# Expert rows padded to half tiles: 72 tiles, the first eight of two experts each, in place of 79 full ones

## Chip, cores and metric

One core of a Trainium2 chip runs the whole program. The metric is the device time of one execution in microseconds (us), the median of the runs; a profiled execution gives the trace.

## What is computed

The input x has 4 x 1024 rows of 256 numbers, the context 4 x 77 rows. First a time-warping alignment of context and normalised rows adds to x. Then comes a layer of experts, the part that the change touches:

```python
x = x + _L0_xattn_ref(ctx_1024, _layernorm(x, axis=-1))
...
weights, idx = _gate(xf, gate_w, gate_b)                 # 2 of 16 experts for each of 4096 rows
combine = (jax.nn.one_hot(idx, E) * weights[..., None]).sum(1)
h1 = jnp.einsum('td,edi->tei', xf, We1) + be1
h3 = jnp.einsum('td,edi->tei', xf, We3) + be3
yo = jnp.einsum('tei,eid->ted', jax.nn.silu(h1) * h3, We2) + be2
y = jnp.einsum('te,ted->td', combine, yo)
z = jax.nn.silu(xf @ ws1 + bs1) * (xf @ ws3 + bs3) @ ws2 + bs2
return (y + z).reshape(shape)
```

Width 256, 128 inner columns for each expert, and two shared experts (z) for all rows.

## The kernel before

Each engine has its own program, written out by hand, and semaphores tie them together. The alignment fills the first half of the time. After it the 4096 rows are routed in four groups of 1024: VectorE picks two experts for each row, PE counts ranks, and POOL scatters each row twice into `slot_rows` in memory, to the place that its expert and rank give (L710). Each expert has its own stretch there; since a tile of 128 rows holds one expert, its last tile is filled up with dummy rows (L552), and the number of tiles is fixed at the worst case, 79. Tiles past the last real one read spare dummy rows (L533).

When the counts are known, VectorE works out the tables (L1844 to L1868): for each tile its expert (`etab`), its first row (`rowf`, `rowtab`) and how many sends each buffer will have seen (`landed`). Small steps that need the result before them go through `link`, which waits for the write. In the same stretch PE works on shared groups: `shared_h(g, m)` (L1186) is the first layer of half m of group g, ScalarE applies silu (L894), VectorE multiplies (`shared_act_half(g, m)`, L1593), PE's `shared_z(g)` (L1208) is the second layer and VectorE's `shared_add(g)` (L1607) adds it to x. Each `shared_h` of a later group waits for the product of the same half of the group before (`act_ready`), as it writes the same PSUM. Six of eight groups are done ahead of the tile loop; SyncE issues the sixteen fills and then the broadcast of the biases be2 into `b2` (L555).

The tile loop (`pipeline`, L312) runs on all engines, one tile a step. SyncE loads `xs` (L561). PE transposes the tile two steps ahead (L1287), computes the first layer of the tile with the expert's weights as the stationary side (L1297) and the second layer of the tile two steps back (L1307). ScalarE and VectorE copy the weights of the tile to come (L952, L1892) and ScalarE the transposed rows (L955); ScalarE applies silu (L962), VectorE multiplies (L1904) and adds b2 to the result (L1884), POOL scatters it to `results` (L726, `send`). Behind the loop SyncE waits until every real tile has landed (L585), then loads the results of four groups (L588), and after PE's last tile the other four. ScalarE and VectorE weight and add them (L973, L1918, L1922) while PE does the shared groups 6 and 7; the last one also adds results by diagonal matrices `diag` that POOL has made ahead of the loop (L717). SyncE stores out (L598).

```python
SLOT_TILES = (2 * TOK + E * (P - 1)) // P
...
def pipeline(eng, step):
    for c in range(-2, 15):
        step(0, c)
    with eng.Fori(1, LOOPS + 1) as i:
        for c in range(7, 15):
            step(i, c)
    for c in range(8 * LOOPS + 15, SLOT_TILES + 3):
        step(0, c)
```

## Time and profile before

| | us |
|---|---|
| median of 3 runs (lowest, highest) | 391.86 (391.11, 395.42) |
| the profiled execution | 390.49 |
| its span, on the one core | 388.7 |
| PE busy in the span | 329.2 |
| VectorE, ScalarE, POOL busy | 294.4, 214.6, 178.8 |

The span runs from the first to the last instruction; the execution's time has a little more around it. In the rows below, PE is the matrix engine, DVE VectorE, ACT ScalarE, and SPq the queue of SyncE's transfers; L with a number is a line of the kernel before. A float32 matmul makes two records, a transpose or a bf16 matmul one. A record's duration holds the time in the pipe, so the distance from one start to the next is what counts in a row of records.

### The profile page before, as it was taken

How to read it: one execution, taken by the hardware profiler on the slowest of the kernel's cores; microseconds unless marked ns; L12 is line 12 of the kernel's file. 1: busy time of each engine (PE TensorE's matmuls, PEld its weight loads, DVE VectorE, ACT ScalarE, POOL GpSimd, SP SyncE). 2: the span in 40 equal slices, each digit the busy share in tenths (PEclk: the TensorE clock that was granted, in tenths of full speed). 3: DMA queues.
4: the chain of work that ended last, by engine and by line, in shares of the span. 5: the costliest groups of instructions: out<-in, count | busy, mean ns of one | idle time of the engine just before them, and what ended most of it. 6: DMA issues, size and time to landing. Idle time of an engine off the chain costs nothing.

```text
span 388.7 us, 10731 instructions
## 1 busy us (share of the span) xinstructions
PE 329.2 (85%) x2767; PEld 255.3 (66%) x2768; DVE 294.4 (76%) x1318; ACT 214.6 (55%) x586; POOL 178.8 (46%) x274
## 2 busy tenths in 40 slices
PE   4993098997108869899999989999999999999995
PEld 4682095996004535455545559999999999997464
DVE  3796899999981898789888236776777776776886
ACT  2576456665001787877631126666666666661980
POOL 8400010000000027777776763777787778778000
PEclk9999565555558999999999999999999999999999
DMA  8720479969031002323337965555555445546996
GB/s 251 239 65 3 112 212 300 323 112 220 31 82 46 3 21 105 110 96 110 108 135 232 268 205 138 174 166 169 171 169 159 151 130 168 146 130 263 415 382 239
DMA packets 48805, 63.74 MB, mean 164 GB/s; under 512 B 10550, under 2 KB 40572, under 8 KB 47743
## 3 DMA queue, kind: packets, MB, share of 16 engines
q1 hardware_dynamic: 41679, 46.30, 40.4%
q0 software_dynamic: 6864, 16.86, 12.2%
q8 instruction: 18, 0.29, 0.4%
q10 hardware_dynamic: 224, 0.12, 0.2%
q14 instruction: 20, 0.16, 0.2%
HBM read 34.94 MB, written 30.28 MB: 168 GB/s over the span
## 4 chain that ended last, share of the span: by engine, by line
PE 47%; DVE 27%; ACT 10%; DMA 7%; issue 4%; POOL 2%; ACTq 1%; SPq 1%; DVEq 0%; POOLq 0%
PE psT L1297 9%; PE psC L1297 9%; PE psT L1307 8%; PE psT L1186 8%; PE psD L1287 4%; ACT back L973 3%; DVE V L1562 2%; DVE R L1487 2%; DMA back<-results 2%; POOL slot_rows L710 2%; PE psD L1157 2%; DMA xk<-in_x 2%; DVE F L1485 2%; DVE mask L1556 2%; DVE M L1493 2%
## 5 line engine op out<-in xcount | busy, mean ns | idle before, releaser
L710 POOL DMA_INDIRECT slot_rows<-stage,slot x64 | 62.1, 971 | 29.7 <-issue 17.4
L1186 PE MATMUL psT<-x2T,sw 128*128 128x512 f32 x128 | 57.7, 593 | 0.5 <-DVE silu L1593 0.5
L726 POOL DMA_INDIRECT results<-ys_near,idx x40 | 39.3, 983 | 22.1 <-POOL quiet L733 12.0
L1307 PE MATMUL psT<-w,hgT 128*128 x158 | 47.2, 382 | 0.6 <-DVE ys_far L1884 0.6
L726 POOL DMA_INDIRECT results<-ys_far,idx x39 | 38.4, 985 | 10.8 <-POOL quiet L733 10.8
L1297 PE MATMUL psT<-xsT,w_now 128*128 128x128 f32 x320 | 42.3, 275 | 0.0
L1297 PE MATMUL psC<-xsT,w_now 128*128 128x128 f32 x312 | 41.2, 275 | 0.0
L1186 PEld LDWEIGHTS psT<-x2T,sw 128*128 128x128 f32 x128 | 23.3, 190 | 24.1 <-issue 22.7
L1297 PEld LDWEIGHTS psT<-xsT,w_now 128*128 128x128 f32 x320 | 38.9, 192 | 0.1
L1297 PEld LDWEIGHTS psC<-xsT,w_now 128*128 128x128 f32 x312 | 38.0, 192 | 0.1
L952 ACT ACTIVATE w_now<-w 128x256 f32 x79 | 32.4, 411 | 6.3 <-issue 6.0
L682 POOL IOTA tile_no<- 128x79 f32 x1 | 0.2, 216 | 71.5 <-PE psT L1127 71.5
L955 ACT ACTIVATE xsT<-psD 128x256 f32<-128x256 f32 x79 | 29.3, 371 | 4.3 <-PE psD L1287 4.3
L1287 PE MATMUL psD<-ident,xs 128*128 128x128 f32 x158 | 30.2, 273 | 1.6 <-DMA xs<-slot_rows 1.4
L1892 DVE COPY w_now<-w 128x256 f32 x79 | 26.0, 331 | 6.2 <-PE psC L1297 5.7
L1904 DVE SCALAR_TENSOR_TENSOR hgT<-psT,w,sg 128x128 f32<-128x128 f32 x40 | 14.0, 351 | 20.8 <-ACT sg L962 20.7
L1287 PEld LDWEIGHTS psD<-ident,xs 128*128 128x128 f32 x158 | 22.0, 141 | 9.8 <-issue 1.5
L962 ACT ACTIVATE sg<-psT,w 128x128 f32<-128x128 f32 x40 | 14.7, 368 | 23.7 <-PE psT L1297 21.9
L1084 PEld LDWEIGHTS psD<-gwT,xT 128*128 128x128 f32 x128 | 25.7, 307 | 0.0
L1084 PE MATMUL psD<-gwT,xT 128*128 128x16 f32 x128 | 25.1, 347 | 0.0
L1307 PEld LDWEIGHTS psT<-w,hgT 128*128 128x128 f32 x158 | 24.0, 192 | 1.3 <-issue 1.3
L894 ACT ACTIVATE silu<-psT,sb 128x512 f32<-128x512 f32 x16 | 10.6, 682 | 25.6 <-PE psT L1186 25.5
(320 smaller groups left out, 769.6 us busy)
## 6 DMA issues: line engine op xcount, KB each, us to landing
xs<-slot_rows SPq DMA_DIRECT2D x79, 129.0 KB
back<-results SPq DMA_DIRECT2D x8, 1024.0 KB, 11.8
slot_rows<-fill SPq DMA_DIRECT2D x32, 129.0 KB, 4.7
xk<-in_x SPq DMA_DIRECT2D x4, 1024.0 KB, 10.5
out<-xk SPq DMA_DIRECT2D x7, 512.0 KB, 9.2
w<-in_L_ffn_We SPq DMA_DIRECT2D x1, 2048.0 KB, 12.9
b<-in_L_ffn_be SPq DMA_DIRECT2D x1, 2048.0 KB, 12.2
slot_rows<-stage,slot POOLq DMA_INDIRECT x64
```

What stands on the lines that cost most here:

```text
L710: pool.indirect_dma_start(out=slot_rows, out_offset=bass.IndirectOffsetOnAxis(ap=slot[:, w, T:T + 1], axis=0), in_=stage[:, T, :], in_offs ...
L726: pool.indirect_dma_start(out=results, out_offset=bass.IndirectOffsetOnAxis(ap=idx[:, u:u + 1], axis=0), in_=ys(u), in_offset=None, bounds ...
L952: act.activation(w_now[:, (c + 2) % 4, 1, :], w13f[:, bass.ds(E * WD + e, 2 * I)], ACT.Copy).then_inc(w_act, 1)
L955: act.activation(xsT[:, (c + 2) % 4, :, :].rearrange("p c t -> p (c t)"), psX[c % 2], ACT.Copy).then_inc(xT_copied, 1)
L962: act.activation(sg[:, c % 2, :], psH[c % 4][:, 0:P], ACT.Silu, bias=w13f[:, bass.ds(e + D, 1)]).then_inc(silu_done, 1)
L1084: mm = pe.matmul(psL[:, 4 * n + k, :], xT[:, n % 2, c, k, :], gwT[:, c, :], start=(c == 0), stop=(c == KC - 1))
L1186: mm = pe.matmul(psT[m][w][:, :, :].rearrange("p a b -> p (a b)"), (sw1, sw3)[w][:, c, m * P:(m + 1) * P], x2T[:, g, c, :], start=(c == 0) ...
L1287: mm = pe.transpose(psX[r % 2][:, k * P:(k + 1) * P], xs[:, r % 8, k * P:(k + 1) * P], ident[:, :])
L1297: mm = pe.matmul(psH[c % 4][:, lo:lo + P], w_now[:, c % 4, k, lo:lo + I], xsT[:, c % 4, k, :], start=(k == 0), stop=(k == KC - 1))
L1307: pe.matmul(psY[c % 2], hgT[:, (c - 2) % 4, :], w2f[:, bass.ds(e, D)], start=True, stop=True).then_inc(y_done, 1)
L1892: dve.tensor_copy(w_now[:, (c + 2) % 4, 0, :], w13f[:, bass.ds(e, 2 * I)]).then_inc(w_dve, 1)
L1904: dve.scalar_tensor_tensor(out=hgT[:, c % 4, :], in0=psH[c % 4][:, P:2 * P], scalar=w13f[:, bass.ds(e + D + 1, 1)], in1=sg[:, c % 2, :], o ...
```

## The change

Each expert's rows are now filled up to a multiple of 64. An expert with an odd number of halves has one left over; the left halves of two experts share a tile. Up to eight such mixed tiles come first, then the full ones: 72 in all. Where there are fewer than sixteen left halves, the rest of the first eight tiles hold two halves of one expert, and go the same way.

In a mixed tile the two halves need different weights and biases. So the first layer is turned round: each half's 64 rows are the stationary side, and the 256 columns of its expert's weights stream; the biases come by a small matmul with a 0/1 matrix (`half_of`) and three bf16 parts of be1, be3 and be2 (`parts_b`). The product, which now has rows where hidden columns should be, is transposed by PE and copied by ScalarE. SyncE loads the nine bias parts, VectorE splits them. POOL copies the second-layer weights of the lower halves. VectorE's tables have more steps. POOL's `diag` moves behind its last send, and VectorE's `shared_add(5)` ahead of the first `combine`.

```diff
-SLOT_TILES = (2 * TOK + E * (P - 1)) // P
-SPARE_TILES = 16
+HALF_ROWS = P // 2
+HALVES = (2 * TOK + E * (HALF_ROWS - 1)) // HALF_ROWS
+SLOT_TILES = (HALVES + 1) // 2
+SPARE_TILES = SLOT_TILES - 2 * TOK // P
+MIX = E // 2
+SPLIT_ROWS = 2 * QUAD + E
...
+    STATIC = 23
+    LOOPS = (SLOT_TILES - STATIC - 3) // 8
 
     def silu_half(g):
         return (g if g < 6 else g + 1) % 2
 
     def pipeline(eng, step):
-        for c in range(-2, 15):
+        for c in range(-2, STATIC):
             step(0, c)
-        with eng.Fori(1, LOOPS + 1) as i:
+        with eng.Fori(2, LOOPS + 2) as i:
             for c in range(7, 15):
                 step(i, c)
-        for c in range(8 * LOOPS + 15, SLOT_TILES + 3):
+        for c in range(8 * LOOPS + STATIC, SLOT_TILES + 3):
             step(0, c)
+
+    def mixed(i, c):
+        return isinstance(i, int) and 0 <= 8 * i + c < MIX
+
+    def xs_count(i, c):
+        return 16 * (i + c // 8 + 2)
...
-                sp.dma_start(slot_rows[bass.ds(at, P), :], fill[:, :]).then_inc(filled, 16)
+                sp.dma_start(slot_rows[bass.ds(at, HALF_ROWS), :], fill[0:HALF_ROWS, :]).then_inc(filled, 16)
 
             sp.wait_ge(h_ready, 2 * 4)
             sp.dma_start(b2[:, :, 0:D], be2.partition_broadcast(P)).then_inc(biases_loaded, 16)
+
+            sp.wait_ge(parts_zeroed, 1)
+            for part in range(3):
+                rows = slice(QUAD * part, QUAD * part + E)
+                for lo, b in ((0, be1), (P, be3), (2 * P, be2)):
+                    sp.dma_start(parts_f[rows, lo:lo + b.shape[1]], b).then_inc(parts_loaded, 16)
+
+            def load_halves(t):
+                if t % 2 == 0:
+                    sp.reg_load([sp_row[(2 * t + k) % 8] for k in range(4)],
+                                half_rows[0:1, t:t + 2, :].rearrange("p t j -> p (t j)"))
+                for j in range(2):
+                    at = sp.snap(sp_row[(2 * t + j) % 8], min_val=0, max_val=E * RG + SPARE_TILES * P - HALF_ROWS)
+                    sp.dma_start(xs[HALF_ROWS * j:HALF_ROWS * j + HALF_ROWS, t, :],
+                                 slot_rows[bass.ds(at, HALF_ROWS), :]).then_inc(xs_loaded[t], 16)
...
-            for u in range(8):
-                load_slots(0, u)
+            for t in range(MIX):
+                load_halves(t)
...
+            pool_expert = [pool.alloc_register(f"pool_expert{u}") for u in range(8)]
             pool.wait_ge(etab_ready, 1)
-            for w in range(2):
-                for u in range(4):
-                    ins = pool.tensor_scalar(diag[:, w, u, :], ident[:, :], wt[:, w, TILES - 4 + u:TILES - 3 + u], None,
-                                             ALU.mult)
-            ins.then_inc(diag_ready, 1)
+            pool.wait_ge(expert_weights_loaded, 112)
+            for t in range(MIX):
+                if t % 4 == 0:
+                    load_four(pool, pool_expert, etab, 0, t)
+                e = expert(pool, pool_expert, t)
+                pool.tensor_copy(w2_now[:, t, :], w2f[:, bass.ds(e, D)]).then_inc(lower_copied, 1)
...
+            for w in range(2):
+                for u in range(4):
+                    ins = pool.tensor_scalar(diag[:, w, u, :], ident[:, :], wt[:, w, TILES - 4 + u:TILES - 3 + u], None,
+                                             ALU.mult)
+            ins.then_inc(diag_ready, 1)
...
+                    if mixed(i, c):
+                        act.activation(sg[:, c % 2, :], psH[c % 4][:, 0:P], ACT.Silu).then_inc(silu_done, 1)
+                    else:
+                        act.activation(sg[:, c % 2, :], psH[c % 4][:, 0:P], ACT.Silu,
+                                       bias=w13f[:, bass.ds(e + D, 1)]).then_inc(silu_done, 1)
+                if mixed(i, c - 1):
+                    act.wait_ge(product_turned, q)
+                    if not head(i, c - 5):
+                        act.wait_ge(y_done, q - 4)
+                    act.activation(hgT[:, (c - 1) % 4, :], psG2[(c - 1) % 4], ACT.Copy).then_inc(product_copied, 1)
...
+            upper, lower = slice(0, HALF_ROWS), slice(HALF_ROWS, P)
+
+            def add_biases(out_, t, lo):
+                for j, rows in enumerate((upper, lower)):
+                    pe.matmul(out_[rows, :], half_of[0:SPLIT_ROWS, t, j, :], parts_b[0:SPLIT_ROWS, lo:lo + 2 * P],
+                              start=True, stop=False)
+
+            def first_layer_of_halves(t):
+                add_biases(psH[t % 4], t, 0)
+                e = expert(pe, pe_expert, t)
+                for k in range(KC):
+                    pe.matmul(psH[t % 4][upper, :], xsT[:, t % 4, k, upper],
+                              w13f[:, bass.ds(k * E * WD + e, 2 * I)], start=False, stop=(k == KC - 1))
+                    mm = pe.matmul(psH[t % 4][lower, :], xsT[:, t % 4, k, lower], w_now[:, t % 4, k, :],
+                                   start=False, stop=(k == KC - 1))
+                mm.then_inc(h_done, 1)
+
+            def second_layer_of_halves(t):
+                add_biases(psY[t % 2], t, 2 * P)
+                e = expert(pe, pe_expert, t)
+                pe.matmul(psY[t % 2][upper, :], hgT[:, t % 4, upper], w2f[:, bass.ds(e, D)], start=False, stop=True)
+                pe.matmul(psY[t % 2][lower, :], hgT[:, t % 4, lower], w2_now[:, t, :],
+                          start=False, stop=True).then_inc(y_done, 1)
...
+                if mixed(i, c - 1):
+                    pe.wait_ge(product_ready, q)
+                    pe.transpose(psG2[(c - 1) % 4], sg[:, (c - 1) % 2, :], ident[:, :]).then_inc(product_turned, 1)
...
+            dve.wait_ge(gathered, TILES)
+            dve.memset(parts_f[0:SPLIT_ROWS, :], 0.0).then_inc(parts_zeroed, 1)
             dve.wait_ge(counted, 1)
...
+            settled(fulls[:, 0:E], te[:, :], -0.5, 0.5)
...
+            dve.tensor_copy(rowtab[:, MIX:], rowf[:, MIX:]).then_inc(etab_ready, 1)
...
             dve.tensor_scalar(landed[:, :], te[:, 0:8], -ROUND, 16.0, ALU.add, ALU.mult).then_inc(landed_ready, 1)
-            for g in range(TILES // GT, EARLY + AHEAD):
+            dve.tensor_scalar(half_of[0:SPLIT_ROWS, :, :, :].rearrange("p t j r -> p (t j) r"),
+                              of_left[0:SPLIT_ROWS, 1, :, :].rearrange("p t j -> p (t j)").unsqueeze(2).to_broadcast(
+                                  [SPLIT_ROWS, 2 * MIX, HALF_ROWS]),
+                              own_e[0:SPLIT_ROWS, :], None, ALU.is_equal)
+            shared_act_half(TILES // GT, 0)
+            dve.wait_ge(parts_loaded, 16 * 9)
+            link(dve.tensor_copy(parts_b[0:SPLIT_ROWS, :], parts_f[0:SPLIT_ROWS, :]))
+            link(dve.tensor_tensor(parts_f[0:SPLIT_ROWS, :], parts_f[0:SPLIT_ROWS, :], parts_b[0:SPLIT_ROWS, :],
+                                   ALU.subtract))
+            mid, last_rows = slice(QUAD, QUAD + E), slice(2 * QUAD, 2 * QUAD + E)
+            start(dve.tensor_copy(parts_b[mid, :], parts_f[mid, :]))
+            link(dve.tensor_copy(parts_b[last_rows, :], parts_f[last_rows, :]))
+            shared_act_half(TILES // GT, 1)
+            link(dve.tensor_tensor(parts_f[last_rows, :], parts_f[last_rows, :], parts_b[last_rows, :], ALU.subtract))
+            dve.tensor_copy(parts_b[last_rows, :], parts_f[last_rows, :]).then_inc(halves_ready, 1)
+            shared_add(TILES // GT - 1)
+            for g in range(TILES // GT + 1, EARLY + AHEAD):
...
+                    if mixed(i, r):
+                        dve.tensor_copy(ys(r), psY[r % 2]).then_inc(y_read, 1)
+                    else:
+                        dve.tensor_tensor(ys(r), psY[r % 2], b2f[:, bass.ds(e, D)], ALU.add).then_inc(y_read, 1)
...
             dve.wait_ge(z_used, 10)
+            shared_add(5)
             combine(0, 0)
             combine(0, 1)
-            shared_add(5)
```

On SyncE, ahead of the tile loop, the rows before are the last fill (L552), the load of `b2` (L555) and the first loads of xs, with the wait for the tables and scatters on the register load ahead of them:

```order
L551 ISA
L552 DMA slot_rows<-fill_75 128x258
L555 DMA b2_173<-in_L0_ffn_be2 128x16x256 [waits h_ready]
L302 TENSOR_LOAD rowtab_164 [waits scattered0,filled,scattered1,spare_filled,etab_ready]
L560 ISA
L561 DMA xs_174<-slot_rows 128x258
L560 ISA
L561 DMA xs_174<-slot_rows 128x258
```

The rows now (L595 is the fill, L598 `b2`, L604 the parts of the biases, L612 a half of xs):

```order
L595 DMA slot_rows<-fill_75 64x258
L598 DMA b2_196<-in_L0_ffn_be2 128x16x256 [waits h_ready]
L604 DMA parts_f_173<-in_L0_ffn_be1 16x128 [waits parts_zeroed]
L604 DMA parts_f_173<-in_L0_ffn_be3 16x128
...
L604 DMA parts_f_173<-in_L0_ffn_be3 16x128
L604 DMA parts_f_173<-in_L0_ffn_be2 16x256
L608 TENSOR_LOAD half_rows_177 [waits scattered0,filled,scattered1,spare_filled,etab_ready]
L611 ISA
L612 DMA xs_197<-slot_rows 64x258
```

Nine loads of parts, three rounds of be1, be3 and be2, stand between `b2` and xs, and each xs tile has two loads.

On VectorE, at the end of the tables, before: the last table step, then both products of group 4 (L1593 `shared_act_half`), the adds of group 3 (L1607) and the products of group 5.

```order
L1867 TENSOR_SCALAR te_151<-te_151 128x8 [waits dve_step]
L1868 TENSOR_SCALAR landed_85<-te_151 128x8 [waits dve_step]
L1593 SCALAR_TENSOR_TENSOR silu_171<-psT01,sb3_72,silu_171 128x512 [waits silu_ready]
L1593 SCALAR_TENSOR_TENSOR silu_171<-psT11,sb3_72,silu_171 128x512 [waits silu_ready]
L1607 TENSOR_TENSOR xk_64<-psC0,xk_64 128x2x256 [waits z_ready]
L1607 TENSOR_TENSOR xk_64<-psC1,xk_64 128x2x256 [waits z_ready]
L1593 SCALAR_TENSOR_TENSOR silu_171<-psT01,sb3_72,silu_171 128x512 [waits silu_ready]
```

Now (L2037 fills `half_of`, L1714 is `shared_act_half`, L2043 to L2051 split the bias parts, L1728 is `shared_add`):

```order
L2036 TENSOR_SCALAR landed_85<-te_151 128x8 [waits dve_step]
L2037 TENSOR_SCALAR half_of_175<-of_left_164,own_e_176 80x1024
L1714 SCALAR_TENSOR_TENSOR silu_194<-psT01,sb3_72,silu_194 128x512 [waits silu_ready]
L2043 CAST parts_b_174<-parts_f_173 80x512 [waits parts_loaded]
L2044 TENSOR_TENSOR parts_f_173<-parts_f_173,parts_b_174 80x512 [waits dve_step]
L2047 CAST parts_b_174<-parts_f_173 16x512 [waits dve_step]
L2048 CAST parts_b_174<-parts_f_173 16x512
L1714 SCALAR_TENSOR_TENSOR silu_194<-psT11,sb3_72,silu_194 128x512 [waits silu_ready,dve_step]
L2050 TENSOR_TENSOR parts_f_173<-parts_f_173,parts_b_174 16x512
L2051 CAST parts_b_174<-parts_f_173 16x512 [waits dve_step]
L1728 TENSOR_TENSOR xk_64<-psC0,xk_64 128x2x256 [waits z_ready]
L1728 TENSOR_TENSOR xk_64<-psC1,xk_64 128x2x256 [waits z_ready]
```

Between the two products of group 4 stand a wait for the loads of the parts and four steps on them; two more stand ahead of the adds of group 3.

On PE, one step of the loop before: two transposes (L1287), the first layer (L1297, four matmuls), the second layer of an earlier tile (L1307).

```order
L1287 MATMUL psD1<-ident_49,xs_174 128x128 [waits xT_copied,xs_loaded7]
L1287 MATMUL psD1<-ident_49,xs_174 128x128
L1297 MATMUL psT01<-xsT_175,w_now_166 128x128 [waits w_dve,gated,w_act,xT_copied]
L1297 MATMUL psT01<-xsT_175,w_now_166 128x128 x3
L1307 ISA [waits y_read,gated]
L1307 MATMUL psT11<-w2_66,hgT_163 128x256
```

In a mixed tile now, behind the same two transposes and two bias matmuls (L1363): first layer of upper and lower half in turn (L1370, L1372), biases and second layer (L1379, L1380), and the product's transpose (L1429).

```order
L334 ISA
L1370 MATMUL psC0<-w13_65,xsT_198 64x256
L1372 MATMUL psC0<-w_now_189,xsT_198 64x256
L1370 ISA
L1370 MATMUL psC0<-w13_65,xsT_198 64x256
L1372 MATMUL psC0<-w_now_189,xsT_198 64x256
L1363 MATMUL psT10<-parts_b_174,half_of_175 64x256 [waits lower_copied,y_read,product_copied]
L1363 MATMUL psT10<-parts_b_174,half_of_175 64x256
L334 ISA
L1379 MATMUL psT10<-w2_66,hgT_186 64x256
L1380 MATMUL psT10<-w2_now_172,hgT_186 64x256
L1429 MATMUL psT01<-ident_49,sg_185 128x128 [waits product_ready]
```

Four matmuls of 128 columns have become four of 256 with 64 stationary columns; one of 256 has become two, and five matmuls are new.

## Rows read from the trace of the kernel before

**Rows 1.** The page's slices: PE's busy tenths in 40 slices of the span.

```profile
PE   4993098997108869899999989999999999999995
```

**Rows 2.** The chain that ended last, in order of time: start us, us, what.

```profile
229.81 2.27 DMA xs<-slot_rows
...
341.55 0.89 PE psC L1297 x8
343.10 0.89 PE psT L1297 x8
...
349.48 2.46 DMA results<-ys_near,idx
```

**Rows 3.** Timeline of PE ahead of the loop: start us, us, engine, line, what.

```profile
218.89 7.03 PE L1186 MATMUL psT<-x2T,sw 128*128 128x512 f32 x16
...
228.80 1.03 PE L1208 MATMUL psC<-sw,silu 128*128 128x256 f32 x4
...
232.49 1.06 PE L1297 MATMUL psT<-xsT,w_now 128*128 128x128 f32 x8
```

**Rows 4.** Timeline of VectorE ahead of the loop.

```profile
200.11 0.17 DVE L1849 TENSOR_SCALAR te<-te 128x16 f32<-128x16 f32 x1
...
215.90 0.75 DVE L1593 SCALAR_TENSOR_TENSOR silu<-psT,sb,silu 128x512 f32<-128x512 f32 x1 [2.68 <-ACT silu L894]
...
229.86 0.69 DVE L1607 TENSOR_TENSOR xk<-psC,xk 128x512 f32<-128x512 f32 x1 [1.26 <-PE psC L1208]
230.69 0.70 DVE L1892 COPY w_now<-w 128x256 f32 x3
```

**Rows 5.** Timeline of PE where pieces narrower than 128 weight columns stand.

```profile
26.80 1.34 PE L1048 MATMUL psD<-ctxT,xT 128*32 128x77 f32 x64
...
123.13 0.27 PE L1126 MATMUL psT<-identb,maskU 128*64 128x128 bf16 x1
...
123.24 0.28 PE L1126 MATMUL psT<-identb,maskU 128*64 128x128 bf16 x1
...
126.72 0.54 PE L1147 MATMUL psC<-ctx_parts,maskT 110*32 110x273 bf16 x12
...
127.55 0.54 PE L1147 MATMUL psC<-ctx_parts,maskT 110*32 110x273 bf16 x12
127.91 0.53 PE L1147 MATMUL psD<-ctx_parts,maskT 110*32 110x273 bf16 x12
```

**Rows 6.** Timeline of POOL: products of diag; a send near the loop's end.

```profile
225.30 4.68 POOL L717 TENSOR_SCALAR diag<-ident,wt 128x128 f32<-128x128 f32 x8
...
352.60 0.98 POOL L726 DMA_INDIRECT results<-ys_near,idx  x1 [0.17 <-POOL quiet L733]
```

**Rows 7.** Timeline of SyncE's queue ahead of the loop.

```profile
200.51 14.74 SPq L552 DMA_DIRECT2D slot_rows<-fill  x16
215.30 0.43 SPq L555 DMA_DIRECT2D b<-in_L_ffn_be  x1
```

**Rows 8.** Landing times: b2; first out store (359 to 361 us); back loads (L588).

```profile
b<-in_L_ffn_be SPq DMA_DIRECT2D x1, 2048.0 KB, 12.2
...
out<-xk SPq DMA_DIRECT2D x1, 512.0 KB, 16.4
...
DMA to landing us min/median/max: 5.0/11.8/19.1
```

**Rows 9.** Stretches: us, length, busy PE PEld DVE ACT POOL, PEclk, DMA share, GB/s.

```profile
32.80:37.40 4.60, 0.00 (x0) 0.00 (x0) 3.81 (x8) 2.73 (x4) 0.00 (x0) 1.00 0.00 0
37.40:42.00 4.60, 0.00 (x0) 0.00 (x0) 4.50 (x8) 3.44 (x4) 0.00 (x0) 0.50 0.22 57
115.70:119.30 3.60, 3.60 (x9) 1.25 (x10) 0.00 (x0) 0.00 (x0) 0.00 (x0) 0.50 0.28 79
119.30:121.00 1.70, 1.70 (x8) 0.58 (x6) 0.00 (x0) 0.00 (x0) 0.00 (x0) 1.00 0.40 86
```

**Rows 10.** Timeline of ScalarE behind the loop.

```profile
359.55 3.30 ACT L973 ACTIVATE back<-back,wt 128x256 f32<-128x256 f32 x8 [6.22 <-DMA back<-results]
```

187 lines of the change are left out of this document (141 added, 46 removed).

## Prediction

> **What bounds the kernel now.** I read the slices of the page first. PE's digits are near 9 from about 150 us to the end and lower before [rows 1], so the expert part of the program, where the change sits, lives on PE time. The chain of waits says the same: in the tile loop it holds nothing but PE, one first layer after another, 1.55 us apart [rows 2], and it enters the loop through the landing of the first xs tile. One period is the sum of PE's records: eight records of 128 columns for the first layer take 0.89 us [rows 2], 0.111 us each, so the second layer (two records of 256 columns) is 0.445 and the two transposes 0.22: 1.555. There is no room in a period for a wait, and none for more PE work.
>
> Ahead of the loop I looked at what PE does while routing ends. It runs the shared groups 3 to 5; the halves of group 5 start at 218.89, its z ends near 229.7, and the first expert layer starts at 232.49 [rows 3]. So PE is filled almost up to the loop, and whatever delays group 5 delays the loop. VectorE stands between: PE's second half of group 5 needs the product that VectorE writes from 215.90 [rows 4].
>
> **What goes: seven tiles.** 79 become 72, at one period each: 7 x 1.55 = -10.8 us. All else has to be paid from that.
>
> **What eight mixed tiles cost on PE.** A mixed tile turns its first layer round: rows become the weights, 64 for each half, and 256 columns stream. The order rows show four bias matmuls, four float32 matmuls in the first layer, two in the second, and one more transpose. One after another that is 4 x 0.11 + 6 x 0.445 + 3 x 0.11 = 3.4 us. If the upper and the lower half, which use different weight columns and different output rows, run side by side, the first two terms halve: 1.56 + 0.33 = 1.9 us. The nearest rows are the two places where pieces of 32 weight columns alternate. 64 float32 records of 77 columns (0.067 us each at the rate above, 4.3 us in all) take 1.34, and twelve records of 273 columns take 0.36 from start to start [rows 5]: more than three at once. With 64 columns the trace has only the mask's transposes, a pair every 0.11 us [rows 5], which is what two would take one after another (128 of 273 columns of 0.12 us, twice); but there 110 weight columns are loaded for 128 streamed, against 64 for 256 here, so the loads may be what paces them. I take side by side.
>
> The change of shape has a price as well. Where twelve 32-column records and four of those transposes alternate, one round takes 0.83 us [rows 5], 126.72 to 127.55, and the parts alone 0.36 + 0.22. The remaining 0.25 us are two changes of shape, and a mixed tile also has two. So a mixed tile takes 2.14 us, 0.59 more than a period, and eight cost +4.7 us; bounds are +2.7 (changes free) and +17 (halves one after another). The Trainium skill (TensorEngine Tiling (Array Packing), section Tiling Modes) says that changing the tiling mode drains the engine, which speaks against this change; the trace agrees, with its 0.25 us a round. With the drain the whole sum below is +6.2, without it +4.2.
>
> ScalarE gets one more copy a mixed tile and VectorE loses its bias addends; both stay below 2.1 us a tile, so they hide behind PE. POOL's eight weight copies follow its last scatter, where eight half-width products took 4.68 us [rows 6]; twice that ends near 235, ahead of the first second layer, so they cost nothing, and if the loop began at its old time the first copy alone would be needed, near 226.5. The moved diag products, 4.68 us, come after the last send and are wanted only by the last shared group, over 15 us later: nothing.
>
> **What the tables and bias parts cost ahead of the loop.** VectorE's table chain grows from 23 instructions to 57. Small linked steps come 0.2 us apart (each 0.17 long [rows 4]), the 256-element ones 0.45; with the memset of 0.4 I add up 6.2 us, which puts the first product of group 4 at 218.6. PE wants it at 218.89 [rows 3]. Up to there the chain just fits.
>
> Behind it stands the new wait, for nine small loads that SyncE issues behind b2. SyncE's sixteen fills take 14.74 us because of their issue, not their size, so halving them moves nothing; b2 goes out at 215.30 now [rows 7] and at 215.7 with the memset, and needs 12.2 us to land [rows 8]. What does a small transfer do behind a large one on that queue? At the end of the trace the first out store, issued at 360.41, lands after 16.4 us, at 376.8; the eight back loads ahead of it, the last issued at 356.6, land up to 19.1 us after issue, at 375.7 [rows 8]. It waited for all of them. So the parts land behind b2: 215.7 + 12.2 + 0.5 = 228.4.
>
> Queued behind that wait on VectorE are the cast (512 elements, about 0.5 by the 0.70 of three 256-element copies), the subtraction (0.7, as the 512-element add), two casts (0.8) and then the product PE is waiting for (0.75) [rows 4]: 2.75 us, so 231.2. PE has finished the first half of group 5 at 222.3 and stands idle for 8.9 us. Earlier in the trace PE stopped at 32.8 and its granted clock was 1.00 up to 37.4 and 0.50 from there; working again from 115.7 it got 0.50 for 3.6 us and then 1.00 [rows 9]. I therefore add half of 3.6 us, 1.8, for the lower of the two levels. The rest of PE's filling is 7.4 us (222.3 to 229.7), then VectorE adds (0.69) and copies the first weights [rows 4], 1.3 with the hand-over: 231.2 + 7.4 + 1.8 + 1.3 = 241.7, where 232.49 stood. That is +9.2 us. The bounds are +2.9, if the parts pass b2 (issued by 220.2, landed 2.2 us later, product at 225.2 instead of 222.3), and +11, if they land 2 us later still.
>
> **What the tail gives back.** The first back loads wait for the last tile that holds rows. In the chain that is the send at 349.48, which lands 2.46 us later [rows 2]; six more sends follow, so 73 tiles hold rows. Counting the router's choices of the reference on these inputs gives the same 73, and with halves 135 halves, eleven of them single: 68 tiles of 72. Then only three empty tiles follow the last full one instead of six. The send that stood fourth from the end began at 352.60 [rows 6], so measured from the loop's end the back loads start 3.1 us later. ScalarE scales from 359.55 [rows 10], as the second load lands, without a break, and VectorE and the last shared groups follow it. +3.1 us; bounds 0 and +3.5.
>
> **Sum.** -10.8 + 4.7 + 9.2 + 3.1 = +6.2 us. The profiled execution took 390.49 us (span 388.7), so 396.7 by it; the median of the three runs is 391.86, which would make it 398.1. I take the middle, 397.4.
>
> **Rivals.** (1) The parts don't wait for b2. For it: they are small, nine loads of 16 rows of at most 1 KB behind b2's 2048 KB. Against it: the store's 16.4 us. Then -10.8 + 4.7 + 2.9 + 3.1 = -0.1, not slower than before: 391 us. The point that decides is the landing of the parts: up to about 222.3 the change is no loss, and each us after that costs one, the clock another 1.8 in all. The Trainium skill (DMA: Bandwidth & Descriptors, section Queues, rings and completion order) says that descriptors are taken in ring order but that completion is not first in, first out per issuing engine, and warns against reading one transfer's semaphore for another's; the store's row shows no overtaking. (2) The halves don't overlap: the mask transposes' 0.11 us speak for it, the 32-column rows against. Mixed tiles then take 3.65 us, +16.8 in place of 4.7: 409 us. (3) The stall comes, but its edges are softer: the granted clock stays up and the tail's 3.1 is half hidden by the store queue: +2.9, 394 us.
>
> **How the numbers follow.** Forecast 0.58, rival 1 0.18, rival 2 0.12, rival 3 0.12. About what a measurement can tell here is 1%, 3.9 us. The forecast's own range is 394 to 401, and a tenth of it lies within 1%; with rival 2 that makes slower 0.63. Rival 1, centred on no change with some 2 us to either side and the mode changes' 2 us below it, gives 0.10 to faster and the rest to same; rival 3 goes to same: 0.27. The range runs from 389.5 to 407: it takes in rivals 1 and 3 and leaves out most of rival 2.
>
> **What would show it.** Right: b2's issue near 215.7, VectorE idle on a DMA of parts until about 228, PE idle from 222 to 231 and a granted clock of 0.5 behind it, a first expert layer near 241.7, mixed tiles about 2.1 us apart, then 1.55, back loads some 3 us after the last first layer. Wrong: parts landed before 223; mixed tiles 3.6 us apart or under 1.7; ScalarE and not PE as the releaser in the mixed tiles.

## The result, and the profile after

The changed kernel took 403.46 us (median of four runs, 402.03 to 405.11), the kernel before 392.74 us beside it: 1.027 times as long, 95% interval 1.022 to 1.032, +10.7 us. A second group of runs on another chip gave 403.98 us against 394.61 us, 1.023 (1.017 to 1.029). The forecast was 397.4 us, from a sum of +6.2: the right direction, a little over half the size (and less than half of the +14.6 us between the two traces below). The profiled execution took 405.11 us, its span is 403.3 us; that of before was 390.49 and 388.7.

I read the two traces at four marks. The first is the first expert layer. PE's timeline of the changed kernel ahead of the loop (start us, us, engine, line, what; in brackets the idle time before and who ended it), which answers to [rows 3]:

```profile
221.06 3.60 PE L1266 MATMUL psT<-x2T,sw 128*128 128x512 f32 x8
236.63 6.60 PE L1266 MATMUL psT<-x2T,sw 128*128 128x512 f32 x8 [11.98 <-DVE silu L1714]
...
246.98 0.60 PE L1391 MATMUL psD<-ident,xs 128*128 128x128 f32 x4
...
248.54 0.30 PE L1363 MATMUL psT<-parts_b,half_of 80*64 80x256 bf16 x2 [0.21 <-DVE w_now L2079]
```

The second half of group 5 (eight matmuls) waits 11.98 us for VectorE's product, then takes 6.60 us where the first half took 3.60, and the first expert layer starts at 248.54 in place of 232.49 [rows 3]: 16.1 us later, where +9.2 was forecast. VectorE stands at the wait for the parts, and SyncE's queue shows when they were sent for (timelines of VectorE and of SyncE's queue; they answer to [rows 4] and [rows 7]):

```profile
219.86 0.74 DVE L1714 SCALAR_TENSOR_TENSOR silu<-psT,sb,silu 128x512 f32<-128x512 f32 x1
233.75 0.42 DVE L2043 CAST parts_b<-parts_f 80x512 bf16<-80x512 f32 x1 [13.15 <-DMA parts_f<-in_L_ffn_be]
...
235.83 0.75 DVE L1714 SCALAR_TENSOR_TENSOR silu<-psT,sb,silu 128x512 f32<-128x512 f32 x1
```

```profile
203.59 16.83 SPq L595 DMA_DIRECT2D slot_rows<-fill  x16
220.47 0.58 SPq L598 DMA_DIRECT2D b<-in_L_ffn_be  x1
221.10 6.99 SPq L604 DMA_DIRECT2D parts_f<-in_L_ffn_be  x9
234.03 1.96 SPq L612 DMA_DIRECT2D xs<-slot_rows  x3
```

The loads of the parts are issued from 221.10 and seen by VectorE at 233.75, 1.8 us behind the landing of b2 (220.47 + 11.5, its time to landing on the page of the profile). The chain that ended last (start, us, what) now runs through that queue, and holds one issue of 3.09 us there, the first behind b2:

```profile
221.10 3.09 SPq L604
...
227.64 6.09 DMA parts_f<-in_L_ffn_be
```

Two stretches show the clock behind the stall (stretch, length, busy us of PE, PEld, VectorE, ScalarE and POOL, granted clock, DMA share, GB/s): 0.54 of full speed, the lower of the two levels for nearly all of it, then full speed. They answer to [rows 9].

```profile
236.60:243.00 6.40, 6.37 (x8) 2.62 (x9) 3.05 (x5) 0.00 (x0) 0.00 (x0) 0.54 0.35 91
243.00:247.00 4.00, 4.00 (x22) 3.17 (x21) 1.45 (x2) 1.10 (x2) 0.00 (x0) 1.00 0.34 89
```

The second mark is the last first layer. In the kernel before it stood here (PE's timeline):

```profile
351.77 1.05 PE L1297 MATMUL psC<-xsT,w_now 128*128 128x128 f32 x8
```

In the changed kernel it stands at 362.08. From the first expert layer to the last first layer it was 351.77 - 232.49 = 119.3 us and is 362.08 - 248.54 = 113.5: -5.7, forecast -10.8 + 4.7 = -6.1. Two mixed tiles of PE's timeline (the bias matmuls that begin a tile's first layer; one pair of upper and lower record):

```profile
251.63 0.30 PE L1363 MATMUL psC<-parts_b,half_of 80*64 80x256 bf16 x2
251.77 0.38 PE L1370 MATMUL psC<-w,xsT 128*64 x1
251.77 0.38 PE L1372 MATMUL psC<-w_now,xsT 128*64 128x256 f32 x1
...
253.75 0.30 PE L1363 MATMUL psC<-parts_b,half_of 80*64 80x256 bf16 x2
```

They are 2.12 us apart, and both halves' records start together. The third mark is the send that the fetched results wait for (below: the deciding send), the fourth ScalarE's first scaling of what was fetched. PE, POOL, the chain and ScalarE of the changed kernel, which answer to [rows 2, 6, 10]:

```profile
362.08 1.05 PE L1408 MATMUL psC<-xsT,w_now 128*128 128x128 f32 x8
```

```profile
362.89 0.97 POOL L790 DMA_INDIRECT results<-ys_near,idx  x1 [0.16 <-POOL quiet L797]
```

```profile
362.89 3.20 DMA results<-ys_near,idx
...
366.67 7.12 DMA back<-results
```

```profile
373.82 3.30 ACT L1053 ACTIVATE back<-back,wt 128x256 f32<-128x256 f32 x8 [10.19 <-DMA back<-results]
```

That send was 351.77 - 349.48 = 2.3 us ahead of the last first layer and is now 0.8 behind it: +3.1, as forecast. Its rows land after 3.20 us in place of 2.46, so ScalarE starts 11.7 us behind the last first layer in place of 7.8, +4.0. From there to the end of the span it is 29.5 us and was 29.2. The sum of the marks is 16.1 - 5.7 + 4.0 + 0.3 = +14.7, against 403.3 - 388.7 = +14.6. A single pair of executions is not the median: in the second profile of the changed kernel the span is 401.1, and 1.8 of the difference lies ahead of the first expert layer.

### The profile page after: what moved, and what is told of

It reads as the page before. It is cut to its first block, busy times and chain, and to the rows that moved or that the text cites. A ratio compares the mean times of both kernels' runs of the same rounds, so it can differ in the third digit from the quotient of the medians.

```text
span 403.3 us, 10389 instructions
## 1 busy us (share of the span) xinstructions
PE 329.7 (82%) x2739; PEld 246.2 (61%) x2740; DVE 295.3 (73%) x1331; ACT 209.0 (52%) x573; POOL 172.6 (43%) x270
## 3 DMA queue, kind: packets, MB, share of 16 engines
q0 software_dynamic: 6528, 16.86, 11.5%
## 4 chain that ended last, share of the span: by engine, by line
PE 48%; DVE 22%; DMA 9%; ACT 8%; SPq 6%; issue 4%; POOL 1%; ACTq 1%; DVEq 0%; POOLq 0%
PE psT L1266 8%; PE psT L1408 7%; PE psC L1408 6%; PE psT L1425 6%; PE psD L1391 4%; PE psC L1288 3%; DVE V L1683 2%; SPq L595 2%; DMA back<-results 2%; DMA xk<-in_x 2%; PE psD L1237 2%; DMA raw<-cost_skew 2%; DVE mask L1677 2%; SPq L604 2%; DVE A L1689 2%
## 5 line engine op out<-in xcount | busy, mean ns | idle before, releaser
L1266 PE MATMUL psT<-x2T,sw 128*128 128x512 f32 x128 | 62.7, 633 | 15.4 <-DVE silu L1714 15.4
L790 POOL DMA_INDIRECT results<-ys_near,idx x36 | 35.1, 974 | 39.2 <-PE psC L1372 25.4
L790 POOL DMA_INDIRECT results<-ys_far,idx x36 | 35.1, 976 | 12.6 <-POOL quiet L797 11.7
L1425 PE MATMUL psT<-w,hgT 128*128 x128 | 38.3, 382 | 0.6 <-DVE ys_far L2072 0.6
L1408 PE MATMUL psT<-xsT,w_now 128*128 128x128 f32 x256 | 33.8, 275 | 0.0
L1408 PE MATMUL psC<-xsT,w_now 128*128 128x128 f32 x256 | 33.8, 275 | 0.0
L1408 PEld LDWEIGHTS psC<-xsT,w_now 128*128 128x128 f32 x256 | 31.2, 192 | 0.1
L1408 PEld LDWEIGHTS psT<-xsT,w_now 128*128 128x128 f32 x256 | 31.1, 192 | 0.0
L1288 PE MATMUL psC<-sw,silu 128*128 128x256 f32 x96 | 23.8, 378 | 0.0
L1053 ACT ACTIVATE back<-back,wt 128x256 f32<-128x256 f32 x40 | 16.5, 498 | 10.2 <-DMA back<-results 10.2
## 6 DMA issues: line engine op xcount, KB each, us to landing
w<-in_L_ffn_We SPq DMA_DIRECT2D x1, 2048.0 KB, 12.5
b<-in_L_ffn_be SPq DMA_DIRECT2D x1, 2048.0 KB, 11.5
```

Source lines behind the costliest of these rows:

```text
L790: pool.indirect_dma_start(out=results, out_offset=bass.IndirectOffsetOnAxis(ap=idx[:, u:u + 1], axis=0), in_=ys(u), in_offset=None, bounds ...
L1053: ins = act.activation(back[g][:, T % 4, w, :], back[g][:, T % 4, w, :], ACT.Copy, scale=wt[:, w, T:T + 1])
L1266: mm = pe.matmul(psT[m][w][:, :, :].rearrange("p a b -> p (a b)"), (sw1, sw3)[w][:, c, m * P:(m + 1) * P], x2T[:, g, c, :], start=(c == 0) ...
L1288: mm = pe.matmul(z, silu[:, silu_half(g), m, (2 * j + u) * P:(2 * j + u + 1) * P], sw2[:, m, :], start=False, stop=(g < 7 and m == MS - 1))
L1408: mm = pe.matmul(psH[c % 4][:, lo:lo + P], w_now[:, c % 4, k, lo:lo + I], xsT[:, c % 4, k, :], start=(k == 0), stop=(k == KC - 1))
L1425: pe.matmul(psY[c % 2], hgT[:, (c - 2) % 4, :], w2f[:, bass.ds(e, D)], start=True, stop=True).then_inc(y_done, 1)
```

## The experiments

Each group of runs has its own chip and its own runs of the kernel before, whose median was 394.4, 391.1, 394.6 and 390.7 us in the four groups. The ratios are to those; what is compared across groups is compared by marks in the traces, with the second profile of the changed kernel (span 401.1, first expert layer 246.78) as the one to compare with. The shared groups that PE works on ahead of the loop are called the filler.

**What the waiting VectorE holds up.** In the first run the products and adds of the shared groups stand ahead of the wait:

```diff
+            shared_act_half(TILES // GT, 1)
+            shared_add(TILES // GT - 1)
+            for g in range(TILES // GT + 1, EARLY + AHEAD):
...
             dve.wait_ge(parts_loaded, 16 * 9)
...
-            shared_act_half(TILES // GT, 1)
...
-            shared_add(TILES // GT - 1)
```

> Edit: on VectorE the products of the shared expert's groups 4 and 5 and their adds stand ahead of the wait for the parts, not behind it; SyncE's queue is as it was. Theory A (the loss ahead of the loop is the filler that stands behind the waiting VectorE): the parts still land near 233.7 us, but TensorE does its 7.4 us of filler from 224.7 on, idles at most 5 us before the expert rows arrive at 236, and the first expert layer starts at 237 to 238.5 in place of 248.5; 11 us less than the changed kernel, 392 us, ratio to before 0.995 to 1.005. Rival B (the transfers themselves are late: b2, the scatter and the rows land late whatever VectorE does, and the clock falls): first expert layer at 243 or later, at most 5 us less, ratio 1.014 or more.

Measured: 397.84 us, ratio 1.009 (1.006 to 1.012). The first expert layer is at 238.17, as Theory A had it; the ratio is above Theory A's 1.005, and two rows say where the rest stays. PE's idle time ahead of the expert rows, and in the chain the last scatter, which lands only after 6.29 us beside b2 and the parts (3.85 in the kernel before):

```profile
234.61 0.66 PE L1391 MATMUL psD<-ident,xs 128*128 128x128 f32 x2 [4.68 <-DMA xs<-slot_rows]
```

```profile
224.69 6.29 DMA slot_rows<-stage,slot
...
235.36 2.15 DMA xs<-slot_rows
```

Behind that stop, with a granted clock of 0.54 from 238 to 243, the first three mixed tiles start 2.7 and 2.4 us apart; without it (the changed kernel) they start 1.5 and 1.6 apart. The 8.6 us gained at the mark shrink to 6.6 of the span, 394.5.

**The parts early.** The zeroing moves to where VectorE waits near 185 us, the nine loads ahead of the fills:

```diff
+                if g == TILES // GT - 1:
+                    dve.wait_ge(gathered, TILES)
+                    dve.memset(parts_f[0:SPLIT_ROWS, :], 0.0).then_inc(parts_zeroed, 1)
                 dve.wait_ge(std2_ready, g + 1)
...
+            sp.wait_ge(parts_zeroed, 1)
+            for part in range(3):
...
             sp.wait_ge(fill_rows_ready, 1)
```

> Edit: the zeroing of the parts and their nine loads stand ahead of the sixteen fills (VectorE zeroes near 185 us, SyncE issues near 186 to 191). Theory A: the parts land before 200 us, VectorE no longer waits at 220, TensorE's idle time of 12 us goes, the rest of the filler ends near 232, and the first expert layer waits only for the scattered rows, 235 to 238; 11 to 13 us less than the changed kernel, 391 us, ratio to before 0.99 to 1.0. Rival B (as in the run above): at most 5 us less, ratio 1.014 or more. Rival C (the nine loads cost the same wherever they are put, as they delay the scatter's packets): the scatter ends 3 us or more later than 227.7, and less than 8 us come back.

Measured: 396.20 us, ratio 1.006 (1.002 to 1.010); span 392.4. VectorE no longer waits, the first expert layer is at 236.31, and the scatter's last instruction ends at 225.2, as in the kernel before: Rival C falls. PE is idle for 3.4 us ahead of the rows all the same, so 10.5 us at the mark become 8.7 of the span, and the ratio is above the 0.99 to 1.0 expected.

Both edits in one kernel:

> Both edits at once. Theory A: they cure the same stall, so the time is that of the better one within 1 us, 390 to 392, ratio 0.99 to 1.0. Rival B (two costs that add): the gains add up, to 20 us or more below the changed kernel, or to 10 if each gave 5.

Measured: 396.55 us, ratio 1.004 (1.001 to 1.007), span 391.5, first expert layer at 235.67. The two edits don't add up: it is one stall. The time is that of the better one within 1 us, but not the 390 to 392 expected: 3.2 us to the old 232.49 are left.

**Which of the two in the queue.** Here the parts only change places with b2:

```diff
-            sp.dma_start(b2[:, :, 0:D], be2.partition_broadcast(P)).then_inc(biases_loaded, 16)
             sp.wait_ge(parts_zeroed, 1)
...
+            sp.dma_start(b2[:, :, 0:D], be2.partition_broadcast(P)).then_inc(biases_loaded, 16)
```

> Edit to the changed kernel: the nine loads of the parts stand ahead of b2's load instead of behind it, both still behind the fills. Theory T (the parts wait for b2's 2 MB in the queues): no issue of theirs takes 3.1 us, the last lands 2 to 4 us behind its issue, 225 to 228 us, VectorE's wait falls from 13.1 us to 5 to 8, b2 lands near 235, and the first expert layer is at 236.5 to 240 in place of 246.8; ratio to before 1.002 to 1.010. Rival U (nine small loads take as long by themselves, as they are many short rows beside the scatter): they land at 229 or later, first expert layer at 242 or later, ratio 1.013 or more.

Measured: 396.31 us, ratio 1.016 (1.013 to 1.020). The nine issues (first row: SyncE's instructions of that line, ns min/median/max) and VectorE's wait:

```profile
L601 SPq DMA_DIRECT2D parts_f<-in_L_ffn_be x9: 411/420/569, 218.0 to 221.9; - x9
```

```profile
223.78 0.57 DVE L2043 CAST parts_b<-parts_f 80x512 bf16<-80x512 f32 x1 [5.43 <-DMA parts_f<-in_L_ffn_be]
```

No issue takes 3 us, the parts are there at 223.78, and the wait is 5.43 us instead of 13.1. So it was b2's 2 MB that held them, Theory T. The first expert layer is at 238.40, within the expectation, and the span of 393.8 is 7.3 below the 401.1 of the changed kernel; the ratio is above Theory T's and would fit Rival U's 1.013 or more, whose marks (parts at 229 or later, first expert layer at 242 or later) the rows rule out. A stop of PE of 4.6 us is left, and the half group behind it again takes 6.1 us in place of 3.6 (granted clock 0.59 from 226.9 to 233): this stop cost nearly as much in the clock as that of 12.0 us.

**The tail.** ScalarE's silu and VectorE's product of group 6 go ahead of the first scaling and combining:

```diff
-            scale_rows(1, 0, 1)
             shared_silu_half(6, 0)
-            scale_rows(2, 0, 1)
+            scale_rows(1, 0, 1)
             shared_silu_half(6, 1)
+            scale_rows(2, 0, 1)
...
+            shared_act_half(6, 0)
             combine(0, 0)
             combine(0, 1)
+            shared_act_half(6, 1)
...
```

> Edit: behind the loop ScalarE's silu and VectorE's product of the shared expert's group 6 stand ahead of the first scaling and combining of the fetched results, not behind the second. Theory D (the end hangs on the landing of the fetched results, 29.2 to 29.5 us before the last instruction in both kernels, with ScalarE and VectorE full behind it): TensorE's idle 3.0 us near 376 and its slow 8.7 us piece go, yet the time stays that of the changed kernel within 1.2 us, ratio to before 1.024 to 1.03. Rival E (TensorE's stall and the clock that it loses set the end): 4 us less, ratio 1.017 or below.

Measured: 403.74 us, ratio 1.023 (1.016 to 1.029). PE's idle time in group 6 goes (thirty-two matmuls in one piece), but it comes back further on:

```profile
367.85 13.90 PE L1266 MATMUL psT<-x2T,sw 128*128 128x512 f32 x32
```

```profile
388.28 0.37 PE L1286 MATMUL psC<-bs_rows,onesb 96*128 96x256 bf16 x1 [2.62 <-DVE xk L2126]
```

Theory D holds: from the first expert layer (247.24) to the end it is 153.6 us, against 154.3 in the second profile of the changed kernel. Behind the landing of the fetched results VectorE works to the end almost without a break, and PE's stop is not what sets it. The next run asks the same from the other side, with two empty tiles fewer:

```diff
-SLOT_TILES = (HALVES + 1) // 2
+SLOT_TILES = (HALVES + 1) // 2 - 2
```

> Edit to the changed kernel: 70 tiles in place of 72; the two left out are empty, as 68 hold rows with these data. Theory D (the end hangs on the send of the last tile with rows, and empty tiles behind it only cover the way back): the last first layer is 3.1 us earlier against the first expert layer, the deciding send stands as far from the first expert layer as it did or at most 1.5 us nearer, and the time is that of the changed kernel within 1.5 us, ratio to before 1.021 to 1.03. Rival H (each tile costs its 1.55 us): 3.1 us less, ratio 1.019 or below.

Measured: 402.14 us, ratio 1.030 (1.027 to 1.032). From the first expert layer to the last first layer it is 110.4 us, 3.1 less; to the deciding send it is 358.86 - 245.08 = 113.8, against 114.4 in the changed kernel's first profile. From the first expert layer to the end it is 399.3 - 245.08 = 154.2 us, against 154.3 in the second profile of the changed kernel: two empty tiles, 3.1 us of PE, are worth nothing.

**The mixed tile.** Both matmuls of the upper half stand ahead of both of the lower half:

```diff
                 for k in range(KC):
                     pe.matmul(psH[t % 4][upper, :], xsT[:, t % 4, k, upper],
...
+                for k in range(KC):
                     mm = pe.matmul(psH[t % 4][lower, :], xsT[:, t % 4, k, lower], w_now[:, t % 4, k, :],
```

> Edit to the changed kernel: in the first layer of a mixed tile both matmuls of the upper half stand ahead of both of the lower half, in place of upper, lower, upper, lower. Theory F (the two halves run beside one another only because neighbours in the order use different halves of the columns): only the pair in the middle still meets, the four 0.21 us steps of a tile's first layer become six to eight, a mixed tile comes every 2.5 to 3.0 us in place of 2.12, and the kernel is 3 to 7 us slower than the changed one, ratio to before 1.033 or more. Rival G (a mixed tile's 2.12 us is set by the round trip over ScalarE and VectorE, or TensorE looks further ahead): every 2.1 to 2.2 us, time as the changed kernel, ratio 1.023 to 1.03.

Measured: 404.33 us, ratio 1.035 (1.032 to 1.038), in the group whose kernel before took 391.1; a mixed tile comes every 2.17 us in place of 2.12. PE's records of one first layer of it (L1370 is the upper half, L1373 the lower):

```profile
249.17 0.38 PE L1370 MATMUL psC<-w,xsT 128*64 x1
249.18 0.43 PE L1373 MATMUL psC<-w_now,xsT 128*64 128x256 f32 x1
249.39 0.38 PE L1370 MATMUL psC<-w,xsT 128*64 x1
249.45 0.38 PE L1373 MATMUL psC<-w_now,xsT 128*64 128x256 f32 x1
```

By the ratio this is Theory F, by the rows Rival G, and the rows decide: the lower half's first record starts 0.01 us behind the upper's although two matmuls stand ahead of it, and the eight records of 256 columns still take 0.87 us, so eight mixed tiles account for 8 x 0.05 = 0.4 us. In the same group the run with two tiles fewer stands at 1.030, 2.2 us below; from the first expert layer to the end it is 400.4 - 245.80 = 154.6 us, against 154.3 in the second profile of the changed kernel: the same time.

**What is left ahead of the loop.** On top of both edits ScalarE's queue fetches the lower halves of three tiles:

```diff
-                for j in range(2):
+                for j in range(1 if t < 3 else 2):
...
+            act.wait_ge(scattered[1], 32 * LAG * (TILES // GT))
+            for t in range(3):
...
+                act.dma_start(xs[HALF_ROWS:P, t, :], slot_rows[bass.ds(at, HALF_ROWS), :]).then_inc(xs_loaded[t], 16)
```

> Edit on top of the run with both edits: the lower halves of the first three tiles are fetched by ScalarE's queue, beside SyncE's, after the same waits. Theory I (what is left ahead of the loop, a first expert layer at 235.7 against 232.5, is the six half loads in one queue, 0.65 us each, where three whole ones stood): the third tile's rows land near 232, the first expert layer starts at 232.5 to 233.5, 2.2 to 3.2 us earlier; with the shorter idle time the clock stays up in the first mixed tiles, which gives another 0 to 2 us; ratio to before 0.992 to 0.998. Rival J (the half loads are slow to land, not to issue; the queues share what limits them): first expert layer at 235 or later, ratio as in that run, 1.001 to 1.006.

Measured: 393.57 us, ratio 1.007 (1.004 to 1.010); first expert layer at 236.10. By the mark that is Rival J's, but the second queue does help: everything ahead of 199 us was 1.7 us later in this profile than in the run with both edits (group 3 at 198.71 against 197.03), the rows are fetched from 230.94 in place of 229.03, and PE has the third tile's rows 4.4 us behind that (235.29) in place of 6.0 (235.06). What the queue saves, the late start takes. VectorE's timeline shows another that came last, the splitting of the parts, which that order had put behind the last add; the first weights are copied only after it. It is worth little, as the first expert layer starts 0.8 us behind the third tile's transposes in place of 0.6:

```profile
234.73 0.42 DVE L2068 CAST parts_b<-parts_f 16x512 bf16<-16x512 f32 x1
235.55 0.70 DVE L2091 COPY w_now<-w 128x256 f32 x3 [0.40 <-issue]
```

The same kernel with the last eight sends no longer waiting for a first layer, and with the edit on the tail:

> Edit on top of that: in the last eight tiles GpSimd sends a tile's rows as soon as they are read, without the wait for the first layer four tiles on, and the silu and product of group 6 stand ahead of the scalings as in the run on the tail. Theory K (after the change the deciding send, four tiles from the end, starts 0.8 us after the last first layer because it waits for that layer): the send of tile 68 goes out 1 to 3 us earlier, the fetched results with it, and the time falls by as much; ratio to before 0.984 to 0.993. Rival L (GpSimd's own pace, 1.36 us a send, or TensorE's work behind the loop sets the end): less than 0.8 us, ratio as the run above.

Measured: 393.38 us, ratio 1.007 (1.004 to 1.009). The send of tile 68 starts at 352.30, 0.6 us behind the last first layer, where it was 0.6 without the edit. Rival L: the sends come one behind another, 1.4 to 1.5 us apart.

Next VectorE's products and adds are back behind the splitting, and the rest is kept:

> The parts early, and the lower halves of the first three tiles by ScalarE's queue; VectorE's products and adds stay behind the splitting of the parts. Theory O (the run with both queues gave nothing because VectorE's splitting, put behind the last add, ended at 235 and had become the last to come): the splitting ends near 222, the third tile's rows land near 233, first expert layer at 233 to 234.5, ratio to before 0.993 to 1.0. Rival J (the half loads land late on any queue): first expert layer at 235.5 or later, ratio 1.002 or more.

Measured: 394.56 us, ratio 0.999 (0.996 to 1.002). The splitting ends at 223.7 and no longer comes last. From the scatter's landing to the third tile's landing it is 230.66 to 235.60, 4.9 us, against 228.46 to 235.06, 6.6, with one queue; so the issues were part of it. But the first expert layer is at 236.21, 2 us later than Theory O had it: everything ahead of 199 us was 1.5 us later than in the run with both edits, and the scatter landed 0.6 us slower. The ratio is Theory O's, the mark Rival J's; less the 2.1 us that came from ahead of it, the mark too would be in Theory O's range, but not for its reason: with the splitting out of the way the mark is where it was in the run before (236.10).

**Run-to-run.** The changed kernel again, in this group:

> The changed kernel once more, unaltered, to be set beside the runs of this call. Theory M (the 2.2 us by which everything ahead of 197 us was late in its first profile are one stretch of half clock at 163.8 us that comes and goes): the piece at 163.8 runs at full clock, the first expert layer is at 246 to 247 and the span 400 to 401.5; ratio to before 1.022 to 1.03. Rival N (the changed tables move something ahead of the loop for good): first expert layer at 248 to 249, span 403.

Measured: 403.98 us, ratio 1.023, span 401.1. The piece at half clock near 164 us is gone, the first expert layer is at 246.78 and the span in the range: Theory M by its marks. In the first profile of the changed kernel the piece was this (PE's timeline):

```profile
163.82 1.74 PE L1288 MATMUL psT<-sw,silu 128*128 128x256 f32 x4
...
165.57 1.91 PE L1288 MATMUL psT<-sw,silu 128*128 128x256 f32 x4
```

The next four start at 167.45; in the second profile the same eight take from 164.42 to 166.37. So the piece is 1.7 of the 2.2 us and not all of them. The sixteen matmuls of group 3 start at 197.23 in the kernel before, at 199.41 in the first profile of the changed one, at 198.35 in the second, and between 196.9 and 199.9 in the profiles of these runs, whatever was changed behind them. The stall itself is as in the first profile:

```profile
235.55 5.92 PE L1266 MATMUL psT<-x2T,sw 128*128 128x512 f32 x8 [11.95 <-DVE silu L1714]
```

**Keeping the clock.** Fourteen matmuls whose result nobody reads stand between the filler and the first expert rows:

```diff
             pe.wait_ge(act_ready, 2 * (EARLY + AHEAD))
+            warm_up(14)
             pipeline(pe, pe_step_of)
```

> On top of that, fourteen matmuls of 512 columns whose result nobody reads stand on TensorE between the filler and the first expert rows (it computes nothing else than the run above). Theory P (after 3 us of idle time the first two mixed tiles run at half clock and take about 1.3 us more each): the clock stays up, the first two mixed tiles come 2.1 to 2.3 us apart, 2 to 3 us less than the run above, ratio 0.986 to 0.994. Rival Q (the clock falls all the same, or the matmuls delay the rows' transposes): within 1 us of the run above.

Measured: 392.62 us, ratio 0.994 (0.991 to 0.997). The stretch of the first expert layers without them (first fence) and with them (second):

```profile
233.80:239.00 5.20, 4.52 (x20) 2.09 (x22) 0.48 (x3) 2.65 (x8) 0.00 (x0) 0.53 0.49 114
```

```profile
234.00:238.00 4.00, 3.17 (x25) 1.72 (x26) 0.54 (x3) 2.59 (x9) 0.00 (x0) 1.00 0.47 117
```

Granted 0.53 there, 1.00 here; the first two mixed tiles start 1.5 us apart in place of 2.7 (the 2.1 to 2.3 expected are the distance of later ones). Theory P, 2.0 us of the span.

**The fills.** Registers four at a time:

```diff
-                sp.reg_load(sp_row[e % 4], fill_row[0:1, e:e + 1])
+                if e % 4 == 0:
+                    sp.reg_load([sp_row[(e + k) % 8] for k in range(4)], fill_row[0:1, e:e + 4])
```

> On top of that, the rows of the fills are loaded into registers four at a time in place of one at a time. Theory R (the one-by-one loads of registers hold SyncE 0.3 to 0.5 us a fill, so b2's 2 MB start late and share the engines with the last scatter): sixteen fills take 10 to 12 us in place of 16 to 17, b2 lands 4 to 5 us earlier, the last scatter lands in 3 us in place of 4.3 to 5, and the first expert layer comes 1 to 2 us earlier; ratio 0.982 to 0.991. Rival S (the scatter's landing does not depend on b2): no difference above 0.5 us.

Measured: 390.58 us, ratio 0.989 (0.985 to 0.993), the lowest ratio of all. The fills:

```profile
202.05 13.12 SPq L602 DMA_DIRECT2D slot_rows<-fill  x16
```

13.1 us in place of 16.2, not the 10 to 12 expected. The rows are fetched from 229.3 in place of 231.5, which is 3.5 us behind the start of the last scatter in place of 4.8: against Rival S, the scatter lands sooner where b2 went out sooner. The first expert layer is at 235.43 in place of 236.12, 0.7 us earlier and not the 1 to 2 of Theory R. With eight of the useless matmuls:

> The last version with eight of the matmuls that nobody reads in place of fourteen (it computes nothing else than that version). Theory V (fourteen end 0.2 to 1.5 us behind the arrival of the first rows and hold them up): first expert layer 0.5 to 1.5 us earlier, clock still up, ratio 0.983 to 0.990. Rival W (the rows come no earlier, or the clock falls in the gap of 1 to 2 us that is left): same time or up to 2 us more, ratio 0.988 or above.

Measured: 389.89 us, ratio 0.999 (0.996 to 1.001), the first expert layer at 235.30 with everything ahead of it 1.2 us later than in the run above, as the half-clock piece near 164 us is there again. Its ratio is Rival W's; its mark, 5.3 us behind the first fetch of rows in place of 6.1, is Theory V's. In microseconds the last two versions are the same, and the kernel before was 394.6 beside the one and 390.7 beside the other. The version with fourteen is 13.4 us below the changed kernel, which ran beside it; the one with eight had none beside it, and by the ratios it is 9 to 11 us below. That they beat the kernel before by more than a measurement tells apart is not settled.

## Why the prediction was right and wrong

**The loop: right.** Mixed tiles are 2.12 us apart where 2.14 was worked out, then 1.55. Upper and lower records start within 0.01 us of each other, each pair 0.21 us behind the last, so rival 2 is out; and the run in another order shows that the order of the code is not what brings them together. The Trainium skill (TensorEngine Tiling (Array Packing), section Tiling Modes) says that tiles of the array operate independently and can load weights and multiply in parallel. The trace agrees, with 0.86 and 0.87 us for eight records of 256 columns in the two orders. What a change of shape costs by itself was not run: the pieces side by side add up to 1.9, so 2.12 leaves some 0.2 us for the two changes that the forecast put at 0.25.

**The tail: right in kind, a little low.** +3.1 us to the deciding send, measured +3.1; its landing took 0.7 us more, so ScalarE's first scaling came 4.0 us later behind the last first layer (3.7 in the second profile), above the bound of 3.5. Four empty tiles follow the last one with rows (the sends after 362.89), where the forecast says three; the send at 352.60 that it measured from has four behind it too, so its 3.1 does not suffer. The runs on the tail show that the end hangs on the fetched results and that empty tiles behind the last full one cost nothing, so of the seven tiles saved only the five with rows were ever worth 1.55 us each.

**Ahead of the loop: right in kind, too small; this is the term that failed.** The parts do wait for b2, as the changed places show, and rival 1 is out. The Trainium skill (DMA: Bandwidth & Descriptors, section Queues, rings and completion order) says that completion is not first in, first out per issuing engine. The trace agrees in part (the nine loads of the parts in the changed kernel, L604):

```profile
DMA to landing us min/median/max: 5.9/6.7/10.3
```

As the trace counts landings, the first of the nine, issued at 221.10, was there after 10.3 us at 231.4, ahead of b2 at 232.0. But VectorE waits for the ninth, and that one landed 1.8 us behind b2.

The term was +9.2 and measured +16.1 in one profile and +14.3 in the other. In the first profile the forecast's mark of 241.7 was missed by 6.8 us. b2 went out 4.8 us later than the 215.7 of the forecast. Of these, 2.2 us were already lost at 199 us (1.7 in the half-clock piece that comes and goes), 0.1 is what the zeroing took beyond the 0.4 of the forecast, 0.4 lies between the table of the fills' rows and the first fill (202.32 to 203.59, before 199.62 to 200.51), and 2.1 is the step of the forecast that failed by most: "SyncE's sixteen fills take 14.74 us because of their issue, not their size, so halving them moves nothing". It moved them to 16.83. One fill's issue, in the kernel before and in the changed one (SyncE's instructions of that line, ns min/median/max):

```profile
L552 SPq DMA_DIRECT2D slot_rows<-fill x16: 332/332/925, 200.5 to 214.9; - x16
```

```profile
L595 SPq DMA_DIRECT2D slot_rows<-fill x16: 473/474/1340, 203.6 to 219.9; - x16
```

332 ns for 128 rows, 474 for 64: 16 x 0.142 = 2.3 us. Then b2 landed 0.7 us sooner than taken, the parts 1.3 later behind it (1.8 for 0.5), and the clock took 6.4 - 3.4 = 3.0 us of the next half group, where 1.8 was carried over from a place at which PE had only 3.6 us of the lower level [rows 9]. 4.8 - 0.7 + 1.3 + 1.2 = 6.6 of the 6.8. In the second profile, without the half-clock piece, the miss is 5.1: b2 3.2 later (the fills took 16.36), its landing 0.1 slower, the parts 0.9 and the clock 0.5 more than taken, 4.7 in all. The same longer issue was missed a second time: a mixed tile's rows are two such loads, 0.47 us each, and as soon as the stall was gone they, with the late landing of the scatter, were what PE waited for. The stall had covered them.

**The sum.** By the marks of the second profile it is 14.3 - 5.7 + 3.7 + 0.2 = +12.5, against 401.1 - 388.7 = +12.4. The medians' +10.7 and +9.4 are lower, as the kernel before was profiled in an execution 2 to 4 us under its medians in these groups, and the changed one's first profile is 1.7 us above its median. So part of the distance between +6.2 and +14.6 is the choice of executions and not the forecast's doing.

## What to carry to other kernels

A small load behind a large one in a queue costs the large one's landing, and an engine that waits for it holds up whatever stands behind the wait: put such loads where the queue is empty, not where their data are first wanted. Halving a transfer need not halve its issue, and here made it longer; count issues at the duration that rows of their own shape and line show. Work saved behind the last useful item of a loop is worth nothing where the end waits for that item, and a stall's price includes the clock of what follows it.

## What the runs showed of the hardware

SyncE took 0.47 us to issue a load or store of 64 rows at an address from a register and 0.33 for 128 of the same rows, in the fills and in the fetches alike. It is not the number of rows alone: the fills near 85 us, of 128 such rows each, took 0.46 us an issue in the kernel before and 0.45 in the changed one. Why was not settled. The first issue behind b2's 2 MB took 3.09 us, and 2.83 in the second profile; with the same loads ahead of b2 none took over 0.57. TensorE ran the lower half's first matmul beside the upper half's first although a second one of the upper half stood between them in the code. And short stops sufficed for the lower clock: one of 4.6 us in the run with the parts ahead of b2, and stops of 2.7, 0.2 and 0.4 us, with three tiles' transposes between them, in the run without the useless matmuls. In the kernel before, stops of 1.2 and 0.3 us at the same place left the clock at 1.00.
